# Four layers of attention on 8 cores: a first block ended first, V's wait moved, the mask in six transfers, projection products among the last tiles

**Profile.** One profiled execution on the slowest core, in us unless ns is written; L12 is line 12 of the kernel. 1 busy time (PEld: TensorE's weight loads), 2 busy tenths in 40 slices (PEclk: granted clock), 3 DMA queues, 4 the chain that ended last, 5 costly groups with the idle time before them and its releaser, 6 DMA issues.

```text
span 1658.2 us, 23771 instructions; the slowest of 8 cores (1651.1 to 1658.2 us)
## 1 busy us (share of the span) xinstructions
PE 1543.5 (93%) x8988; PEld 1312.5 (79%) x8988; DVE 1032.6 (62%) x1783; ACT 935.8 (56%) x1723; POOL 559.9 (34%) x506
## 2 busy tenths in 40 slices
PE   4889898999999999999998989999999999799997
PEld 4678897775788888888877878888888777678876
DVE  6227796524576666768756347777777866644553
ACT  2237784227766666667713457777667832355552
POOL 0136672120333334334311143443444411323220
PEclk9899999999999999999999999999999999889999
DMA  3410002321000000000042100000000021300002
GB/s 118 124 39 1 1 2 100 120 61 30 20 10 10 10 10 20 11 1 1 1 140 99 48 29 10 10 18 13 11 11 1 1 80 64 99 26 26 23 10 58
DMA packets 20993, 60.83 MB, mean 37 GB/s; under 512 B 2928, under 2 KB 3952, under 8 KB 20752
## 3 DMA queue, kind: packets, MB, share of 16 engines
q1 hardware_dynamic: 17728, 51.70, 10.3%
q10 hardware_dynamic: 3152, 7.61, 1.2%
HBM read 52.22 MB, written 7.08 MB: 36 GB/s over the span
## 4 chain that ended last, share of the span: by engine, by line
PE 73%; DVE 11%; ACT 7%; issue 4%; DMA 3%; POOL 1%; SPq 0%; ACTq 0%; DVEq 0%; POOLq 0%
PE pvb L693 12%; PE ptb L663 9%; PE pjb L433 5%; PE pjb L434 5%; PE pjb L435 5%; PE scb L433 4%; PE scb L434 3%; PE scb L435 3%; PE scb L646 3%; PE scb L727 3%; PE scb L648 3%; DVE negmax L1210 3%; PE scb L647 3%; PE scb L728 3%; PE scb L729 3%
## 5 line engine op out<-in xcount | busy, mean ns | idle before, releaser
L1364 POOL TENSOR_SCALAR probs<-probs,rinv 128x1024 f32<-128x1024 f32 (+2 forms) x312 | 295.9, 950 | 541.4 <-DVE rinv L1215 540.9
L1210 DVE TENSOR_REDUCE negmax<-scb 128x1 f32<-128x1024 f32 (+2 forms) x312 | 313.4, 1005 | 183.0 <-PE scb L648 133.8
L933 ACT ACTIVATE high<-ptb 128x512 fp32r<-128x512 f32 (+2 forms) x528 | 279.5, 572 | 198.7 <-PE ptb L663 196.9
L1223 DVE TENSOR_TENSOR low<-ptb,high 128x512 fp32r<-128x512 f32 (+2 forms) x528 | 326.4, 652 | 16.8 <-ACT high L933 14.5
L940 ACT ACTIVATE probs<-scb,negmax 128x1024 f32<-128x1024 f32 (+2 forms) x312 | 294.8, 945 | 53.2 <-DVE negmax L1210 51.8
L1319 POOL TENSOR_TENSOR wlow<-wraw,whigh 128x768 fp32r<-128x768 f32 x82 | 151.3, 1845 | 467.2 <-ACT whigh L777 467.1
L663 PE MATMUL ptb<-ident,probs 128*128 128x128 f32 x1992 | 274.3, 275 | 25.7 <-DVE low L1223 25.3
L663 PEld LDWEIGHTS ptb<-ident,probs 128*128 128x128 f32 x1992 | 233.0, 141 | 69.5 <-issue 38.7
L693 PE MATMUL pvb<-high,vop 128*128 128x256 f32 (+1 forms) x983 | 250.9, 293 | 8.9 <-DVE low L1223 4.7
L693 PE MATMUL pvb<-low,vop 128*128 128x256 f32 (+1 forms) x983 | 240.1, 282 | 0.0
L693 PEld LDWEIGHTS pvb<-high,vop 128*128 128x128 f32 x983 | 187.4, 191 | 11.3 <-issue 5.6
(11 more groups left out here) (153 smaller groups left out, 2550.3 us busy)
## 6 DMA issues: line engine op xcount, KB each, us to landing
wraw<-wq_in SPq DMA_DIRECT2D x24, 384.0 KB, 3.5
wraw<-wo_in SPq DMA_DIRECT2D x24, 384.0 KB, 3.6
wraw<-wk_in SPq DMA_DIRECT2D x20, 384.0 KB, 3.1
wraw<-wv_in SPq DMA_DIRECT2D x20, 384.0 KB, 2.9
x_mid<-x ACTq DMA_DIRECT2D x12, 512.0 KB, 4.9
probs<-x_mid SPq DMA_DIRECT2D x12, 512.0 KB, 4.1
x<-xT_in SPq DMA_DIRECT2D x6, 512.0 KB, 11.0
x<-mask_in SPq DMA_DIRECT2D x1, 3072.0 KB, 20.4
```

The lines of the kernel that those rows point to most:

```text
L933: act.activation(split_of(high, kind, g, cols), bank_of(kind, g, b, cols), ACT.Copy).then_inc(S["high_done"], 1)
L1210: dve.tensor_reduce(negmax[:, g % COLS:g % COLS + 1], score_of(kind, g, t), AX.X, ALU.max, negate=True).then_inc(S["max_done"], 1)
L1223: dve.tensor_tensor(split_of(low, kind, g, cols), bank_of(kind, g, b, cols), split_of(high, kind, g, cols).bitcast(F32), ALU.subtract) \
L1364: pool.tensor_scalar(prob, prob, rinv[:, g % COLS:g % COLS + 1], 1.0, ALU.mult, ALU.mult) \
```

**Starting point.**

| what | value |
|---|---|
| time, median of 3 | 1670.68 us (1669.94 to 1672.09) |
| profiled execution | 1659.97 us, its span 1658.2 us |
| spans of the 8 cores | 1651.1 to 1658.2 us |
| TensorE busy | 1543.5 us, 93% |
| VectorE, ScalarE, GpSimd busy | 1032.6, 935.8, 559.9 us |
| TensorE waited for a weight block's low part (L1319) | 13.4 us, 4 times |
| TensorE waited for the tiles' low parts (L1223), at transposes | 25.3 us, 30 times |
| transfer of the mask (3072 KB) | 20.4 us |

**Computes.**

```python
# x: (2, 32, 32, 768); 12 heads of 64; 1024 tokens per image
x = x + L0(_gn(x))   # 7x7 neighbourhood attention, 4 key/value heads
x = x + L1(_gn(x))   # full attention, bias, relative positions in rows and columns
x = x + L2(_gn(x))   # full attention, bias
x = x + L3(_gn(x))   # as L1
# each L: qkv = x @ W; softmax(q k^T * scale + terms); (attn @ v) @ W_out
# _gn: group norm over 32 groups of 24 channels and all pixels
```

**Change tried.**

- `first_products`: chunk 3 is done for all four banks, then chunks 4 and 5 for the first block, then for the second.
- The mask goes out as six transfers of 512 KB, each behind a weight block, instead of one of 3072 KB.
- TensorE waits for V before the first transposes of a layer's tiles, no longer before the first scores.
- In layers 0 to 2 products of the first projection block that need no low parts of the outputs are computed among the last tiles: high by high and low by high for its first half, high by high for its second. In layers 1 and 2 the first half is in the bank `pjb`. In layer 0 three of the six copies `pair_high` move to steps 58, 64 and 70, and the fourth to 91.
- GpSimd makes layer 0's first three query parts high, low, high, low, high, low instead of three high and three low.

```diff
-PAIR_STEP = ({90: 0}, {83: 0, 85: 1, 88: 2, 91: 3, 94: 4})
+PAIR_STEP = ({58: 0, 64: 1, 70: 2, 91: 3}, {83: 0, 85: 1, 88: 2, 91: 3, 94: 4})
...
+        def proj_bank(kind, c, h):
+            return pjb[:, 0, :] if kind == 1 and (c, h) == (0, 0) else scb[:, 2 * (c % 2) + h, :]
...
-                    if u.kind == 0 and place == 2:
-                        sp.wait_ge(S["xn_ready"], u.at("xn_ready", CH))
-                        sp.dma_start(heads[D:P], mask_in.unsqueeze(1).to_broadcast([D, HEADS, TOK])) \
+                    if u.kind == 0 and 2 <= place < 2 + PAIRS:
+                        if place == 2:
+                            sp.wait_ge(S["xn_ready"], u.at("xn_ready", CH))
+                        pair = slice(2 * (place - 2), 2 * (place - 1))
+                        sp.dma_start(heads[D:P, pair], mask_in.unsqueeze(1).to_broadcast([D, 2, TOK])) \
                             .then_inc(S["mask_in"], 16)
...
-                    for c in range(GN_CH, CH):
-                        pe.wait_ge(S["xn_ready"], u.at("xn_ready", c + 1))
-                        for i in range(4):
-                            slot = u.place(names[i // 2], i // 2 if kind < 2 else 0) % 2
-                            mm = weights_by_x(banks[i], slot, c, i % 2)
-                            if c == CH - 1:
-                                mm.then_inc(S["q_ps" if kind < 2 else ("k_ps", "vt_ps")[i // 2]], 1)
+                    order = [(GN_CH, i) for i in range(4)]
+                    order += [(c, 2 * pair + i) for pair in range(2) for c in range(GN_CH + 1, CH) for i in range(2)]
+                    for c, i in order:
+                        if i == 0:
+                            pe.wait_ge(S["xn_ready"], u.at("xn_ready", c + 1))
+                        slot = u.place(names[i // 2], i // 2 if kind < 2 else 0) % 2
+                        mm = weights_by_x(banks[i], slot, c, i % 2)
+                        if c == CH - 1:
+                            mm.then_inc(S["q_ps" if kind < 2 else ("k_ps", "vt_ps")[i // 2]], 1)
...
-                pe.wait_ge(S["v_done"], u.at("v_done", 2))
                 if u.layer == 0:
                     pe.wait_ge(const_done, 6)
...
                     pe.wait_ge(S["scaled"], u.at("scaled", g + 1))
+                    if g == 0:
+                        pe.wait_ge(S["v_done"], u.at("v_done", 2))
...
+                def product(c, h, j, parts=(0, 1, 2)):
+                    bank, i, cols = proj_bank(kind, c, h), PAIR_ORDER[kind][j], slice(h * HALF, (h + 1) * HALF)
+                    w_high, w_low = (w[:, u.place("o", c) % 2, i, :] for w in (whigh, wlow))
+                    if 0 in parts:
+                        pe.matmul(bank, w_high, out_high(i)[:, cols], start=(j == 0), stop=False)
+                    if 2 in parts:
+                        mm = pe.matmul(bank, w_low, out_high(i)[:, cols], start=False, stop=False)
+                    if 1 in parts:
+                        mm = pe.matmul(bank, w_high, out_low(j)[:, cols], start=False, stop=(j == CH - 1))
+                        if j == CH - 1:
+                            mm.then_inc(S["proj_ps"], 1)
+
+                def early_product(h):
+                    if h == 0:
+                        split_is_ready("o", 0)
+                        if kind == 0:
+                            pe.wait_ge(S["exp_done"], u.at("exp_done", u.tiles - 3))
+                    else:
+                        pe.wait_ge(S["exp_done"], u.at("exp_done", u.tiles))
+                    for j in range(len(PAIR_STEP[kind])):
+                        if h == 0:
+                            pe.wait_ge(S["o_high"], u.at("o_high", j + 1))
+                        product(0, h, j, (0, 2) if h == 0 else (0,))
+
+                last_values = u.tiles + VALUE[kind] - 2
                 for s in range(u.last_steps()):
+                    if kind < 2 and s in (u.tiles, last_values):
+                        early_product(0 if s == u.tiles else 1)
                     fill(s)
...
-                            for h in range(2):
-                                product(c, h, j)
+                            done = j < len(PAIR_STEP[kind])
+                            product(c, 0, j, (1,) if done else (0, 1, 2))
+                            product(c, 1, j, (2, 1) if done else (0, 1, 2))
...
-                    for k in range(3):
-                        set_high(k)
...
                 for k in range(3):
+                    if kind == 0:
+                        set_high(k)
                     set_low(k)
```

More of the change, by code:

```diff
@@ L127 @@
 RAISED = {
-    "params_in": by_kind(16, 16, 16), "mask_in": by_kind(16, 0, 0), "rel_in": (0, 16, 0, 16),
+    "params_in": by_kind(16, 16, 16), "mask_in": by_kind(16 * PAIRS, 0, 0), "rel_in": (0, 16, 0, 16),
     "xe_in0": by_kind(16 * 3, 16 * 3, 0), "xe_in1": by_kind(16 * 3, 16 * 3, 0),
@@ L721, in unit @@
                     return
[L723 to L731, removed]
                 for c in range(CH):
@@ L882, in unit @@
                     elif kind == 0:
-                        act.wait_ge(S["mask_in"], u.at("mask_in", 16))
+                        act.wait_ge(S["mask_in"], u.at("mask_in", 16 * PAIRS))
                     act.wait_ge(S["q_dve"], u.at("q_dve", 2 * PAIRS))
@@ L1275, in add @@
                     cols = slice(h * HALF, (h + 1) * HALF)
-                    dve.scalar_tensor_tensor(x[:, c, 1, cols], scb[:, 2 * (c % 2) + h, :], par[:, u.layer % 2, 2, c:c + 1],
+                    dve.scalar_tensor_tensor(x[:, c, 1, cols], proj_bank(kind, c, h), par[:, u.layer % 2, 2, c:c + 1],
                                              probs[:, c % 2, cols], ALU.add, ALU.add).then_inc(S[f"added{h}"], 1)
@@ L1346, in unit @@
                 if kind == 0:
-                    pool.wait_ge(S["mask_in"], u.at("mask_in", 16))
+                    pool.wait_ge(S["mask_in"], u.at("mask_in", 16 * PAIRS))
                     pool.wait_ge(S["q_act"], u.at("q_act", 2 * PAIRS))
                     pool.wait_ge(S["q_dve"], u.at("q_dve", 2 * PAIRS))
-                    for k in range(3):
-                        set_high(k)
                 def set_low(k):
```

**Forecast.** TensorE was taken to bound the kernel, busy 1543.5 of 1658.2 us. Setup of layer 0 (8 us), setups of layers 1 and 2 (5) and layer ends (4) sum to 17 us, less 1 to 2: 1655.5 us, range 1650 to 1662.

**Effect.** Run time went down by 0.98%.

| | median | range |
|---|---|---|
| before | 1670.68 us | 1669.94 to 1673.73 us |
| after | 1655.23 us | 1652.7 to 1759.98 us |

The medians are 15.5 us apart. Two of the five executions after took 1726.28 and 1759.98 us, with the cores of one die at a granted clock of 0.87 to 0.90, and without them the median is 1654.26 us and the ratio 0.9902, with an interval of 0.9884 to 0.992. The slowest core of the profiled execution before had a mean granted clock of 0.981 and a span of 1658.2 us, the one after 0.973 and 1653.2 us, so these two traces differ by 5 us only.

A forecast was written before the change was run, and what follows sets the result against it.

The forecast's parts named there:

- The fourth weight block sat behind the 3 MB mask: Layer 0 setup: TensorE's 3.72 us wait goes with 512 KB of mask ahead, plus 2 us from about ten slow products.
- The third block's wait shrinks by 1.4 us: Setups of layers 0 to 2: the first block ends six products earlier, so waits of 4.11, 2.03 and 3.52 us shrink.
- Lower clock behind those waits: Layer 1 setup: shortening the wait of 2.03 us may bring back some 1.6 us of lower clock.
- V's wait: Setups of layers 1 and 2: worth 0.3 us each, since the first scores wait for the low part of Q.
- the query parts: Layer 0 setup: half a split order on GpSimd gives about 1 us.
- The early products: Ends of layers 0 to 2: they fill waits; 1 us each in layers 1 and 2, 2 us in layer 0.
- layer 0's third block: Layer 0 setup: the wait of 4.11 us shortens as the first block ends 1.4 us earlier.
- layer 1's setup: Layer 1 setup: 1.4 us off the wait of 2.03 us, some 1.6 us of lower clock, 0.3 us for V.
- layer 0's end: End of layer 0: 2 us from early products, with copies to the high part moved ahead.
- layer 2's setup: Layer 2 setup: 1.4 us off the wait of 3.52 us and 0.3 us for V.
- The strongest way to no gain: Last tiles: early products and layer 0's ScalarE copies give every shortened wait back, 1671 us; chances 0.04 same, 0.02 slower.

**Why the prediction was right, and where its steps were not.**

The kernel was predicted at 1655.5 us, 15 us less, and took 1655.23. The main cause of the measured gain is that TensorE's waits in the setups of layers 0 to 2 became shorter or went away, and with them products at the lower clock behind them. With the granted clock at 0.98 or more the whole change took 13.6 us off a core's span (1652.90 to 1639.35 us). In the medians of the cores the setup of layer 0 was 6.3 us shorter (86.5 to 80.2 us), that of layer 2 4.2 us (80.9 to 76.7) and that of layer 1 1.8 us (104.1 to 102.3).

- *The fourth weight block sat behind the 3 MB mask: 3.72 us of wait and 2 us of lower clock behind it.* This held. With the mask in six transfers alone the wait was gone and the setup of layer 0 took 81.3 us, 5.2 us less; executions with every core at a clock of 0.975 or more took 1652.1 to 1653.3 us instead of 1657.0 to 1660.8. The two figures were those of one core; over the eight the wait was 2.52 to 5.75 us, and slow products followed it on five. On the core that was read they were eight and not about ten, 1.6 us.
- *The third block's wait shrinks by 1.4 us when the first block ends six products earlier.* Wrong in layer 0, where that wait stayed at 4.1 us. ScalarE's reads of the first block waited until 46.4 us for a bias, which VectorE made only after 2.62 us of clearing a buffer and 1.90 us of copies. The kernel before had it too: ScalarE sat idle for 7.97 us until the bias was there at 47.2 us, although the first block's last product had begun at 45.34 us. Right in layers 1 and 2 (2.04 to 0.70 us, 3.52 to 2.17 us).
- *Lower clock behind those waits comes back in layer 1 only, 1.6 us.* The right mechanism, mostly at the wrong place. In layer 1 six products 0.43 us apart followed the wait of 2.03 us on two cores of eight; the prediction had read one of these two. Their setup took 106.9 us instead of 104.1. In layer 2 7 to 13 such products followed the wait of 3.52 us on every core. With the block order changed alone, 7 or 8 followed the wait of 2.17 us on four cores and none on the other four, and that setup was 2.5 us shorter in the median, not 1.4; in the whole change it was 4.2 us shorter. The Trainium skill's page "TensorE: Matmul & The Clock Gate", in its part on the clock gate, gives 1.2 GHz for an idle array and 2.4 GHz for a busy one. With that the trace agrees: 512 columns would take 0.43 and 0.21 us at these two clocks (an estimate from the page's figures), and products stood 0.43 us apart at a granted clock of 0.50 and 0.23 us apart at 1.00.
- *V's wait is worth 0.3 us in layers 1 and 2, and the query parts 1 us in layer 0.* Held: alone they brought 1.1 us. The wait for V became one for the low part of the queries: 2.04 us became 1.8 us in layers 1 and 2, and 3.9 us, in two waits, became 3.2 us in layer 0.
- *The early products bring 1 us each in layers 1 and 2, since VectorE's low parts of 1.24 us then hold TensorE back, and 2 us in layer 0.* The limit in layers 1 and 2 held: 3.4 us of products left the projection, which shrank by 0.67 us. Layer 2 gave more, since early products filled a wait of 2.26 us among its last tiles: these were 1.6 us shorter in the whole change than in the same change without the early products (380.1 to 378.5 us). Layer 0 was over-estimated: its tiles grew by 2.0 us there (150.9 to 153.0) and its projection shrank by 2.2 (54.3 to 52.2), so about 0.2 us and not 2. I had seen three copies going ahead as a gain, and the products ahead of the last transposes cost the tiles nearly what the projection saved. No run separates the copies from the products.
- The sum came out by luck in part. Too large were the terms for layer 0's third block (by 1.4 us), for layer 1's setup (3.3 us were counted, 1.8 came) and for layer 0's end (by 1.8 us); too small was the one for layer 2's setup (1.7 us counted, 4.2 came), and what follows layer 2's projection, counted at nothing, was about 1 us shorter. These nearly cancel.

The prediction also had no step for this: the parts are not additive. Alone they brought 3.5, 3.5, 1.8 and 1.05 us, together 9.9, and the whole 13.6. A part of the rest is seen in layer 2's setup. With the block order changed alone it took 77.2 to 79.2 us, half of the cores having slow products behind the wait; with the mask and V's wait changed too it took 76.7 or 76.8 us on every core and none had them. Where the other 2 to 3 us come from is not shown.

The strongest way to no gain, delays of the last tiles that give every shortened wait back, didn't come about: layer 0's tiles grew by 2 us, those of layer 1 by 0.1, and those of layer 2 shrank.

**What to carry to other kernels.**

Look at what the engine just ahead of a wait was itself waiting for: a block that ends earlier frees nothing if its reader is held by something small behind a long clearing on another engine. Judge an idle stretch by the products behind it too: behind one of 3.5 us 7 to 13 products took 0.2 us more each. Read a wait on all cores before it is priced, since the same wait was 2.5 us on one core and 5.8 us on another. The gains of parts taken alone need not add up to that of the whole, here 9.9 and 13.6 us, so measure the whole beside them.

**What the runs showed of the hardware.**

The products of one kernel were spaced in three ways: 0.23 us, 0.43 us, and 0.26 us in projections on cores whose stretch had a granted clock under 1, as core 3 of the whole change: 0.81 from 251 to 320 us, while core 4 of the other die had 1.00. The timeline of that core:

```profile
287.64 0.43 PE L717 MATMUL scb<-xl,wlow 128*128 128x512 f32 x1
287.90 0.43 PE L719 MATMUL scb<-high,whigh 128*128 128x512 f32 x1
288.16 0.43 PE L715 MATMUL scb<-xh,whigh 128*128 128x512 f32 x1
```

In the same stretch core 0, which is on the die of core 3, had 1.00:

```profile
251.00:320.00 69.00, 67.00 (x332) 52.97 (x331) 41.37 (x78) 17.12 (x25) 12.38 (x8) 1.00 0.39 132
```

The Trainium skill's page "TensorE: Matmul & The Clock Gate" states, in its part on the clock gate, that a peak-current limiter takes the whole die to 13/16 of the clock, which is 0.81, once three of its cores run dense matmuls. The level agrees with this trace, the reach doesn't: cores 2 and 3 had 0.81, while cores 0 and 1 of their die had 1.00, and so had the four cores of the other die with the same program. No run here shows what sets it off.

The level of the clock moves the time of one kernel as much as the change does. Beside the whole change, five executions of the kernel before took 1670.1 to 1675.5 us with two cores at a mean clock of 0.965 to 0.970 (cores 4 and 5, or 6 and 7) and the rest at 0.98 or more, and sixteen took 1656.9 to 1664.4 us with every core at 0.975 or more. The first five executions of the kernel before took 1669.94 to 1673.73 us; their cores' clocks are not on record. At the higher clocks the two kernels took 1658.9 and 1643.4 us, 15.5 us apart as in the first measurement.
